# A decoder layer with a mixture of experts: reordered normalisation, additions, one transposition and expert front

## What was changed

In attention, the first product of VectorE's normalisation now goes to the outputs and the Newton step is applied to these instead of to the inverse; the product moves from step 7 to step 3. GpSimd's addition of the second block (kb = 1) is issued one head at a time; in the self-attention the four parts stand at steps 6, 8, 10 and 11, among the masks. The exponentials of the fourth block wait for their own head. The transposition of step 15 stands ahead of the two chunks of projections there.

```diff
-                    act.wait_ge(added, 4 * n + j // 2 + 1)
+                    act.wait_ge(added, adds_before(n) + j + 1)
...
+            adds_at = {False: {6: ((1, 0, 1),), 8: ((1, 1, 2),), 10: ((1, 2, 3),), 11: ((1, 3, 4),), 12: ((2, 0, 2), (2, 2, 4))},
+                       True: {8: ((1, 0, 1), (1, 1, 2), (1, 2, 3), (1, 3, 4)), 12: ((2, 0, 2), (2, 2, 4))}}
...
-            def refine(n):
-                dve.wait_ge(refined, 2 * n + 1)
-                dve.scalar_tensor_tensor(out=rec[:], in0=extra[:], scalar=2.0, in1=rec[:], op0=ALU.add,
-                                         op1=ALU.mult).then_inc(refined, 1)
...
             def divide(n):
                 dve.wait_ge(o_copied, n + 1)
-                dve.wait_ge(refined, 2 * n + 2)
-                dve.tensor_tensor(o_sb[:], o_sb[:], rec[:], ALU.mult).then_inc(o_divided, 1)
+                dve.wait_ge(inverse_done, 2 * n + 2)
+                dve.tensor_tensor(o_sb[:], o_sb[:], rec[:], ALU.mult).then_inc(o_scaled, 1)
+
+            def refine(n):
+                dve.wait_ge(refined, n + 1)
+                dve.wait_ge(o_scaled, n + 1)
+                dve.scalar_tensor_tensor(out=o_sb[:], in0=extra[:], scalar=2.0, in1=o_sb[:], op0=ALU.add,
+                                         op1=ALU.mult).then_inc(o_divided, 1)
...
+                if q == 3 and in_groups(n - 1):
+                    divide(n - 1)
                 if q == 4 and in_groups(n - 1):
                     refine(n - 1)
-                if q == 7 and in_groups(n - 1):
-                    divide(n - 1)
...
+                if q == Q - 1 and turned_s(n, q):
+                    turn(turned_s(n, q))
                 for u, k in parts[:1]:
                     chunk(u, k)
```

```diff
-            dve.wait_ge(const_loaded, 16 * 3)
             for b in range(B):
                 row_stats(b)
+                if b == 4:
+                    dve.wait_ge(const_loaded, 16 * 3)
...
-            for i in range(PAIRS):
+            for i in range(2):
                 store_rec(i)
...
                 act.activation(at_col[:, ts, 0], same_col[:, ts], ACT.Copy, scale=numbers_p).then_inc(col_ready[0], 1)
+            for i in range(2, PAIRS):
+                store_rec(i)
+            act.preload_act_table(ACT.Gelu)
...
+            for half in range(2):
+                ts = slice(HALF * half, HALF * (half + 1))
+                dve.wait_ge(same_ready, half + 1)
+                dve.tensor_tensor(at_col[:, ts, 1], same_col[:, ts], t_no[:, ts].unsqueeze(2).broadcast_to([P, HALF, COLS]),
+                                  ALU.mult).then_inc(col_ready[1], 1)
...
-            dve.tensor_scalar(ids[:], id_f, float(NO_ROW), None, ALU.add).then_inc(ids_ready, 1)
+            for to in (cur[:].rearrange("p i r -> p (i r)"), ids[:]):
+                n = to.shape[1]
+                dve.tensor_scalar(to, sorted_[:, 0:n], float(NO_ROW), None, ALU.add).then_inc(ids_ready, 1)
...
+            sp.wait_ge(placed, 4)
+            sp.wait_ge(loaded[weight_sem[LENT]], 16)
+            sp.wait_ge(gathered[0], 16 * R)
+            load_weights(LENT)
```

More of the change, by code:

```diff
@@ L91, in scores_of, with adds_before @@
         return [(n + 1, i // NB, i % NB) for i in range(first, first + N_SCORES[q])]
+    def adds_before(n):
+        return 6 * n
     def measured(n, q):
@@ L236, in attention_layers @@
         added, inverse_done = sem("added"), sem("inverse_done")
-        refined = sem("refined")
+        refined, o_scaled = sem("refined"), sem("o_scaled")
         o_copied, o_divided, oT_high, oT_ready = sem("o_copied"), sem("o_divided"), sem("oT_high"), sem("oT_ready")
@@ L428, in mask_diagonal, with add_probs @@
                                    pattern=[[0, 2], [1, P]], channel_multiplier=-1).then_inc(masked, 1)
-            def add_probs(n, kb, half):
-                q0, js = from_q(n, kb), slice(2 * half, 2 * half + 2)
-                pool.wait_ge(exp_done, Q * n + J * kb + 2 * half + 2)
+            def add_probs(n, kb, j0, j1):
+                q0, js = from_q(n, kb), slice(j0, j1)
+                pool.wait_ge(exp_done, Q * n + J * kb + j1)
                 pool.wait_ge(pv_done, NB * n + 1)
                 if not is_cross(n):
-                    pool.wait_ge(masked, 2 * (NB * n + kb) + half + 1)
+                    pool.wait_ge(masked, 2 * (NB * n + kb) + (j1 + 1) // 2)
                 if kb == 2:
-                    pool.wait_ge(added, 4 * n + half + 1)
+                    pool.wait_ge(added, adds_before(n) + j1)
                 total = tile_of(n, 0)[:, js, q0:S]
                 pool.tensor_tensor(total, total, tile_of(n, kb)[:, js, q0:S], ALU.add).then_inc(added, 1)
+            adds_at = {False: {6: ((1, 0, 1),), 8: ((1, 1, 2),), 10: ((1, 2, 3),), 11: ((1, 3, 4),), 12: ((2, 0, 2), (2, 2, 4))},
+                       True: {8: ((1, 0, 1), (1, 1, 2), (1, 2, 3), (1, 3, 4)), 12: ((2, 0, 2), (2, 2, 4))}}
             def add_bias(b, t):
@@ L466, in _ @@
                     stack_head(pool, n + 2, POOL_HEAD)
-                if q in (8, 12) and in_groups(n):
-                    for half in range(2):
-                        add_probs(n, q // J - 1, half)
+                if in_groups(n) and q in adds_at[is_cross(n)]:
+                    for part in adds_at[is_cross(n)][q]:
+                        add_probs(n, *part)
                 u = finished(n - 1, 14) if q == 6 else finished(n, 0) if q == 7 else None
@@ L519, in exponent @@
                     act.wait_ge(pv_done, NB * (n - 1) + 3)
-                    act.wait_ge(added, 4 * (n - 1) + 2 + j // 2 + 1)
+                    act.wait_ge(added, adds_before(n - 1) + J + j // 2 + 1)
                 if kb in (1, 2) and n >= 1 and j == 0:
                     act.wait_ge(aux_full, aux_at["den", n - 1] + 1)
-                if kb == 3 and j % 2 == 0:
+                if kb == 3:
                     act.wait_ge(pv_done, NB * n + 2)
-                    act.wait_ge(added, 4 * n + j // 2 + 1)
+                    act.wait_ge(added, adds_before(n) + j + 1)
                 i = Q * n + J * kb + j
@@ L655, in residual_of_inverse @@
                 dve.tensor_tensor(extra[:], extra[:], rec[:], ALU.mult).then_inc(refined, 1)
-            def refine(n):
-                dve.wait_ge(refined, 2 * n + 1)
-                dve.scalar_tensor_tensor(out=rec[:], in0=extra[:], scalar=2.0, in1=rec[:], op0=ALU.add,
-                                         op1=ALU.mult).then_inc(refined, 1)
-                dve.wait_ge(refined, 2 * n + 2)
-                dve.sem_inc(aux_free, 1)
             def divide(n):
                 dve.wait_ge(o_copied, n + 1)
-                dve.wait_ge(refined, 2 * n + 2)
-                dve.tensor_tensor(o_sb[:], o_sb[:], rec[:], ALU.mult).then_inc(o_divided, 1)
+                dve.wait_ge(inverse_done, 2 * n + 2)
[5 more added lines that the diff above has]
+                                         op1=ALU.mult).then_inc(o_divided, 1)
+                dve.wait_ge(o_divided, n + 1)
+                dve.sem_inc(aux_free, 1)
             def low_of_output(n):
@@ L839, in sums @@
                 begin_aux(("den", n))
-                pe.wait_ge(added, 4 * (n + 1))
+                pe.wait_ge(added, adds_before(n + 1))
                 q0 = from_q(n, NB - 1)
@@ L859, in _ @@
                     max_rows(n + 1)
-                for t in (turned_aux(n, q), turned_s(n, q)):
-                    if t:
-                        turn(t)
+                if q < Q - 1:
+                    for t in (turned_aux(n, q), turned_s(n, q)):
+                        if t:
+                            turn(t)
                 for key in found[1:]:
@@ L966, in expert_layer @@
         mv = take(2 * NB * 2).rearrange("p (a t s) -> p a t s", a=2, t=NB)
-        id_f = take(COLS)
         def table(n):
@@ L996, in expert_layer @@
         totals = [hidden[:, n, 0:1] for n in (1, 3)]
-        sorted_ = py[:, 0, 0:2 * COLS].rearrange("p (v c) -> p v c", v=2)
+        sorted_ = py[:, 0, 0:COLS]
         const_step, const_loaded = sem("const_step"), sem("const_loaded")
@@ L1043, in load_weights @@
                         loaded[weight_sem[e]], 16)
-            for e in [e for e in range(E) if e != LENT] + [LENT]:
-                if e < NB:
+            for e in range(E):
+                if e < LENT:
                     sp.wait_ge(loaded[weight_sem[e]], 16)
-                if e == LENT:
-                    sp.wait_ge(placed, 4)
-                load_weights(e)
+                if e != LENT:
+                    load_weights(e)
             sp.wait_ge(experts_ready, 1)
@@ L1057, in tile @@
                 sp.dma_start(b2_rows[:, i], b2[bass.ds(e, 1)].rearrange("o d -> (o d)").partition_broadcast(P)).then_inc(b2_loaded[i], 16)
-            with sp.Fori(0, LAPS) as lap:
+            for i in range(RING):
+                tile(0, i)
+            sp.wait_ge(placed, 4)
+            sp.wait_ge(loaded[weight_sem[LENT]], 16)
+            sp.wait_ge(gathered[0], 16 * R)
+            load_weights(LENT)
```

(44 more changed lines are left out.)

## The computation

```python
x = x + self_attention(layernorm(x), w_qkv, b_qkv, w_dense, b_dense)        # causal, 16 heads of 32
x = x + cross_attention(layernorm(x), ctx, mask, Wq, bq, Wk, bk, Wv, bv, Wo, bo)
x = x + experts(layernorm(x))                                               # 8 experts, one for each token

def attention(q, k, v):                       # q, k, v: 8 batches, 16 heads, 512 rows, 32 columns
    return softmax(mask(q @ k.T / sqrt(32))) @ v

def experts(y):                               # y: 4096 tokens of 512
    p = softmax(y @ Wg + bg); e = argmax(p)
    return p[e] * (gelu(y @ W1[e] + b1[e]) @ W2[e] + b2[e])
```

## The kernel as it stood

| what | before |
|---|---|
| time, median of 3 runs | 2080.35 us (2080.26 to 2083.16) |
| the profiled execution's own time | 2084.53 us |
| its span in the profile | 2082.7 us |
| mean granted TensorE clock | 0.973 |
| TensorE busy | 1894.5 us (91%) |
| VectorE busy | 1391.2 us (67%) |
| ScalarE busy | 1139.1 us (55%) |
| GpSimd busy | 968.3 us (46%) |
| TensorE busy from 860 to 1400 us (540 us) | 524.09 us |
| TensorE busy from 1760 to 1780 us (20 us) | 2.93 us |

### Its profile

One profiled execution on the slowest core, in us unless ns is written; L12 is line 12 of the kernel. 1 busy time (PEld: TensorE's weight loads), 2 busy tenths in 40 slices (PEclk: granted clock), 3 DMA queues, 4 the chain that ended last, 5 costly groups with the idle time before them and its releaser, 6 DMA issues. The chain is left out here.

```text
span 2082.7 us, 34400 instructions
## 1 busy us (share of the span) xinstructions
PE 1894.5 (91%) x10910; PEld 1323.8 (64%) x10910; DVE 1391.2 (67%) x2836; ACT 1139.1 (55%) x2179; POOL 968.3 (46%) x1024
## 2 busy tenths in 40 slices
PE   3999999999999989999999999999999836799997
PEld 2666666666666756656666656665666325689896
DVE  3656666665766677777676767676776426588886
ACT  3445555555545555555555555565555406677885
POOL 3344554454454455444444445444444415344554
PEclk9999999999999999999999999999999967899999
DMA  6444455546355564434454544535343359322220
GB/s 201 98 106 108 113 114 128 129 95 143 96 116 122 134 168 110 107 104 110 102 123 102 118 106 112 112 81 123 84 106 77 77 155 347 120 88 76 86 86 26
DMA packets 138086, 239.93 MB, mean 115 GB/s; under 512 B 31114, under 2 KB 32434, under 8 KB 137872
## 3 DMA queue, kind: packets, MB, share of 16 engines
q1 hardware_dynamic: 105728, 191.00, 33.6%
q0 software_dynamic: 21968, 46.42, 11.4%
q10 hardware_dynamic: 10240, 0.64, 0.3%
HBM read 115.63 MB, written 50.02 MB: 80 GB/s over the span
## 5 line engine op out<-in xcount | busy, mean ns | idle before, releaser
L529 ACT ACTIVATE attn_probs<-attn_sT 128x512 f32<-128x512 f32 (+3 forms) x1024 | 528.7, 518 | 514.0 <-PE attn_sT L819 502.4
L439 POOL TENSOR_TENSOR attn_probs<-attn_probs 128x1024 f32<-128x1024 f32 (+2 forms) x256 | 514.3, 2040 | 212.2 <-ACT attn_probs L529 211.8
L635 DVE TENSOR_REDUCE attn_m_col<-attn_sS 128x1 f32<-128x512 f32 x512 | 340.1, 685 | 170.0 <-PE attn_sS L803 166.8
L803 PE MATMUL attn_sS<-attn_stack 97*128 97x512 f32 (+2 forms) x1024 | 374.0, 375 | 43.2 <-DVE attn_m_col L635 22.8
L819 PE MATMUL attn_sT<-attn_stack 98*128 98x512 f32 (+2 forms) x1024 | 388.9, 391 | 2.7 <-ACT attn_probs L529 2.7
L641 DVE CUSTOM_DVE_ANT_0 attn_sS<-attn_sS,attn_cT_low 128x128 f32<-128x128 f32 x496 | 240.9, 503 | 179.1 <-PE attn_sS L803 176.3
L819 PEld LDWEIGHTS attn_sT<-attn_stack 98*128 98x128 f32 x1024 | 188.9, 190 | 209.5 <-ACT attn_probs L529 127.0
L427 POOL TENSOR_SCALAR_AFFINE_SELECT attn_probs<-attn_probs 128x256 f32<-128x256 f32 x256 | 111.3, 452 | 401.1 <-ACT attn_probs L529 401.1
L803 PEld LDWEIGHTS attn_sS<-attn_stack 97*128 97x128 f32 x1024 | 194.4, 190 | 115.1 <-DVE attn_m_col L635 51.6
L834 PE MATMUL attn_o_ps<-attn_probs,attn_V 128*32 128x512 f32 (+3 forms) x2048 | 234.3, 529 | 25.7 <-POOL attn_probs L427 15.7
L783 PE MATMUL attn_pj<-attn_xT_high,attn_w_high 128*128 128x512 f32 x384 | 154.0, 401 | 3.9 <-DVE attn_w_low L601 3.9
(11 more groups left out here) (191 smaller groups left out, 3823.3 us busy)
## 6 DMA issues: line engine op xcount, KB each, us to landing
attn_stack<-attn_stage SPq DMA_DIRECT2D x672, 128.0 KB, 2.3
attn_rows<-in_x_dram SPq DMA_DIRECT2D x64, 256.0 KB, 4.1
attn_rows<-x_after_self SPq DMA_DIRECT2D x64, 256.0 KB, 4.5
moe_w<-in_L_ffn_W_dram SPq DMA_DIRECT2D x16, 1024.0 KB, 14.7
attn_stack<-attn_stage POOLq DMA_DIRECT2D x96, 128.0 KB, 3.4
x_after_self<-attn_rows SPq DMA_DIRECT2D x32, 256.0 KB, 2.6
x_after_self<-in_L_attn_b_dense_dram POOLq DMA_DIRECT2D x32, 256.0 KB, 4.8
attn_rows<-in_ctx_dram SPq DMA_DIRECT2D x32, 256.0 KB, 2.9
```

Source lines behind the costliest of these rows:

```text
L439: pool.tensor_tensor(total, total, tile_of(n, kb)[:, js, q0:S], ALU.add).then_inc(added, 1)
L529: act.activation(tile_of(n, kb)[:, j, q0:S], sT[:, i % 2, q0:S], ACT.Exp, scale=SCALE).then_inc(exp_done, 1)
L635: dve.tensor_reduce(to, sS[:, k % 2], AX_X, ALU.max).then_inc(s_free, 1)
L803: pe.matmul(sS[:, k % 2, 0:width], stack[0:ROW_MAX, m % 2, 0, j, qb * P:(qb + 1) * P], stack[0:ROW_MAX, m % 2, 1, j, 0:width], start=True, ...
```

## Expected

TensorE was taken to bound attention, so only its waits count: 4, 6 and 4, about 14 us, less some 3, gives 11 us; with 9 us from the expert front, 20 us, for 2060 us, between 2045 and 2075.

## On the chip

Run time went down by 2.2%.

The change makes the kernel faster by more than twice what was forecast: 2036.11 us (median of 4 runs, 2032.81 to 2036.55) against 2081.76 us for the kernel before (median of 4 runs). The ratio is 0.9775, with a 95% interval of 0.9758 to 0.9792. The profiled execution took 2036.4 us, and its span is 2034.7 us against 2082.7 us.

What follows compares the result with a forecast made beforehand.

Steps and rivals of the forecast that it cites:

- That TensorE sets the time in attention and that only its waits can be won: Attention: TensorE is busy for nearly the whole stretch, so only its few waits can be won; about 11 us net.
- That the product takes 1.66 us because GpSimd adds beside it, and 0.7 to 1.0 us in step 3,: Attention, VectorE's product of two SBUF operands: 1664 ns beside GpSimd's additions at step 8, expected 0.7 to 1.0 us at step 3.
- That the shorter product wins 4 of the 22.8 us in which TensorE waits for VectorE's maxima: Attention: a shorter product shortens the VectorE queue in which the maxima stand, winning 4 of TensorE's 22.8 us wait.
- That the shorter additions win 6 of the 15.7 us in which TensorE waits for GpSimd's masks: Attention: additions of one head hold a mask up about half as long, winning 6 of 15.7 us.
- That GpSimd has little to do at step 3: Attention, step 3: GpSimd has little to do there, so the product moved there should take 0.7 to 1.0 us.
- That exponentials would wait some 3 us for later additions: Attention: the fourth block's exponentials newly wait on additions that end later, costing some 3 us of about 14 us won.
- That the transposition moved ahead wins 4 us: Attention: the transposition moved ahead wins 4 of TensorE's 9.9 us wait for the low part of the transposed rows.
- That the expert front wins 9 us: Expert front: about 4 us from the small constant's wait, 1 from the stores, about 4 from the first gather; 9 us.

## Review

### Why the prediction was wrong

The measured outcome, 46 us less, has one main cause: a product of two SBUF operands on VectorE met GpSimd's additions, and TensorE paid for it in nearly every cross-attention group. The product began just after the start of an addition of 2.38 us and took 2.63 us instead of 0.68 us; two maxima queued behind it; TensorE, which needs the score banks that they free, waited 0.53 us, and with the slower starts of the next three matrix products it was set back by some 0.93 us, of which the whole change won 0.77 us a group. With nothing changed but a wait that keeps the addition off the product, the ratio to the kernel before was 0.984, some 33 us. The Trainium skill, page "SBUF — State Buffer", section "Who interferes with whom", states that a VectorE instruction with two SBUF inputs contends with a GpSimd instruction that reads SBUF, that the port pair which they share is an exclusive lock, and that the order of issue decides who blocks. These traces agree in both directions: the product ended 0.55 us after the addition that had started 0.30 us before it, and in the kernel after a mask of 0.41 us took 0.81 us where the product had started first. In a third place, a subtraction shown in the last section, the trace differs from the rule on the order of issue, and the measurement decides.

Step by step:

- **That TensorE sets the time in attention and that only its waits can be won** holds in the main: attention got 45.4 us shorter. But more was won than the trace lists as waits: these fell from 75.2 to 43.6 us, by 31.6 us.
- **That the product takes 1.66 us because GpSimd adds beside it, and 0.7 to 1.0 us in step 3,** holds: 0.685 us.
- **That the shorter product wins 4 of the 22.8 us in which TensorE waits for VectorE's maxima** is the step that failed. This wait fell to 6.0 us, by 16.8 us, and it was worth more than its length, as one counted as 0.53 us set TensorE back by some 0.93 us: the 32 cross-attention groups got 30.6 us shorter, some of it by the transposition. The mean over all 64 groups, 1664 ns, hid that the product took 2.40 us in the cross-attention, where the maxima are longest. The prediction also gave the shorter additions nothing here. By themselves they brought the ratio to 0.980, as the product then met an addition of 1.26 us. The product's move and the shorter additions remove the same waits: the product moved alone, to step 4, gave 0.986; the whole change, with both, 0.9775.
- **That the shorter additions win 6 of the 15.7 us in which TensorE waits for GpSimd's masks** holds for the additions alone, where 9.4 us were left. Not for the whole change, where the wait grew to 19.6 us. That GpSimd has little to do at step 3 does not hold in the self-attention: the product, moved there, fell on a mask in 29 of 32 groups. With the old product put back into the kernel after, the wait was 9.7 us and the ratio 0.972. Part of the change works against the rest; by how much is open, as these two kernels were timed in separate sessions (in their profiled executions attention differs by 6.8 us).
- **That exponentials would wait some 3 us for later additions** is wrong: in the kernel before ScalarE waited 4.5 us for additions, in the kernel after no such wait is left.
- **That the transposition moved ahead wins 4 us** was too low: alone it took the wait for the low part of the transposed rows from 9.9 to 1.8 us and gave a ratio of 0.996, some 8 us.
- **That the expert front wins 9 us** was too high: it got 4.7 us shorter in the two profiled executions, and 6 to 7 us between the other kernels with the old front and those with the new one. The load that it begins with landed 5.5 us after its start instead of 9.3 us, 3.8 us of the 4 us forecast, and the gather took 4.9 us instead of 7.7 us, 2.8 us of 4 us. The indices were ready some 5 us sooner after the front's start (1770.5 - 1702.5 = 68.0 us before, 1720.0 - 1657.1 = 62.9 us after). But the stores of the row factors, two of which now start behind a product of ScalarE, landed 3.9 us after the indices were ready, and the gather needs them. This was read from the traces and not tried by itself.

### What to carry to other kernels

When an instruction of VectorE takes far longer than its like of the same size, lay its start beside GpSimd's rows, split the mean by stage, and see what queues behind it: here 2 us in an engine that was busy 67% of the time cost TensorE some 0.9 us in nearly every one of 32 groups. Three cures worked here by themselves, moving one of the two, letting one wait, or cutting GpSimd's instruction short; the first and the last, tried together, did not add up. After a move, look for what the instruction meets at its new place.

### What the runs showed of the hardware that was not expected

The same meeting was in two other places. In one self-attention group of the kernel before, the subtraction for a new weight (two SBUF operands) took 4.63 us instead of 0.68 us, while GpSimd ran two additions (3.88 us together) beside it. VectorE first, then GpSimd:

```profile
759.78 4.63 DVE L686 TENSOR_TENSOR attn_w_low<-attn_w_low,attn_w_high 128x512 fp32r<-128x512 f32 x1
764.34 0.69 DVE L641 CUSTOM_DVE_ANT_0 attn_sS<-attn_sS,attn_rows 128x512 f32<-128x512 f32 x1
```
```profile
759.93 3.88 POOL L439 TENSOR_TENSOR attn_probs<-attn_probs 128x768 f32<-128x768 f32 x2
```

By these records the subtraction starts 0.15 us before the first addition, and yet it ends 0.60 us after the second, which itself starts 1.94 us after the subtraction. So here the instruction that was there first did not go first.

TensorE waited up to 3.7 us for a maximum in this group, and it is 5.2 us shorter after; a part of that is the granted clock, which was 0.94 in this group before and 1.00 after. In the expert front the first two one-hot operations took 2.60 us each while GpSimd formed its product beside them and the other two, behind it, 1.21 us; all four took 1.22 us once that product had moved to VectorE. So the move, which looks like more work for the busier engine, cost no more than it saved: 7.39 us of one-hot rows before, 4.63 us and 1.95 us for the product after.
